# Experts: where the next expert's weights are split, one token chunk earlier on two engines

## The chip, the cores and the metric

One core of one Trainium2 chip. The metric is the device time of one execution in microseconds (us), the median of the runs shown. TensorE (PE) does the matrix products, VectorE (DVE), ScalarE (ACT) and GpSimd (POOL) the elementwise work, and SyncE (SP) issues the DMAs. Each engine works through its own list of instructions in order and waits on semaphores for the others.

## What is computed

Four transformer layers on 2048 tokens of width 128, each an attention part and a feed-forward part. Layers 0, 1 and 3 have a mixture of experts as the feed-forward part. Cut to what matters (layer 3; layer 1 has a ninth, shared expert with weight 1, layer 0 has `relu(x @ w1 + b1) @ w2 + b2` with a hidden width of 512 in place of the gated form with 256):

```
for e in range(E):
    g = silu(xf @ gate_proj_w[e].T)
    u = xf @ up_proj_w[e].T
    y = g * u @ down_proj_w[e].T
    out = out + comb[:, e:e + 1] * y
```

Every expert is computed for every token; `comb` is zero where a token is not routed to the expert.

## The kernel before

`experts_phase` runs the experts of a layer one after the other, and each expert over four chunks of 512 tokens (B = 4, numbered c = 0 to 3). Tokens lie along the free axis. A product in fp32 precision is made of three passes over rounded fp32r operands: high weight times high activation, high times low, low times high (`PASSES`), where the high part is the rounded value and the low part is what the rounding left. So each expert's weights must be split before its first product: VectorE writes the high parts (`split_weights`, the casts of L1250 for the up weights and L1251 for the down weights), GpSimd the low parts (L1329 and L1331). Loaded weights and split weights have two buffers each, indexed by the parity q of the expert.

Order on each engine in step e (expert e's four chunks), once the first expert is over:

- TensorE (`step`, L1146): in chunk c the up products of the **next** chunk (L1133, 12 matmuls), then the down products of chunk c (L1141; 6 matmuls in layers 1 and 3, 12 in layer 0). The next chunk of c = 3 is chunk 0 of expert e + 1, and there `up` first waits for that expert's split (`w_split`, L1125). Down waits for the low part of the hidden chunk (`lo`, L1151) and for the weighting of two chunks before (L1152).
- ScalarE (`chunk`): silu of the gate half (L1200) or relu with bias (L1204), then the rounded high part of the hidden chunk (L1190).
- VectorE (`step`, L1291): in chunk c, `hidden` of the next chunk, that is the gate products (L1258, layers 1 and 3) and the low part of the hidden chunk (L1269), then the weighting of chunk c's down result by the routing weight (L1302). In chunk c = 1, between the two, `split_weights` for expert e + 1; it waits for that expert's load (L1248) and for the down products of expert e - 1 (L1249), which used the same buffer.
- GpSimd (`step`, L1344): in each chunk it adds the weighted result into `acc` (L1352). In chunk c = 2, ahead of that, `split_weights` for expert e + 1, which waits for VectorE's two casts (L1328).
- SP (`step`, L1090): waits for the split of expert e (`w_split`, L1093), loads the weights of expert e + 2 into the staging buffer now free (L1076, L1078), then waits for all additions of step e - 1 and loads the routing row of expert e + 1 (L1087); in layer 0 a bias load follows (L1083).

The product and the addition are tied by `added` too: VectorE may write the weighted chunk into one of two buffers only when the addition of two chunks before is done (L1301). The chunk in which each engine splits is set by one condition each, L1295 on VectorE and L1346 on GpSimd. `following(e, q, i, B - 1)` is the next expert, or nothing at the last one. Experts 0 and 1 are split ahead of the steps, so a layer with 8 experts splits six in its steps, and layer 1 with 9 splits seven.

Of the kernel before, what the change touches and what calls it, by code (L numbers as in the profile page):

```python
# [24 lines left out]
B, T = 4, 512  # L25
# [36 lines left out]
def cols(c):  # L62

    return slice(c * T, (c + 1) * T)
# [946 lines left out]
def experts_phase(nc, g, layer, kind, gate, up_names, down_name, n_experts, ff, gated, b1_name=None,  # L1011
# [14 lines left out]
    with g.sb("w_up", [P, 2, NU, ff], F32) as wu, \  # L1026
# [25 lines left out]
        def experts(eng, step):  # L1052

            with eng.Fori(0, turns) as i:
                step(i * 2 + 1, 1, i)
                step(i * 2 + 2, 0, i + 1)
            for e in range(2 * turns + 1, n_experts):
                step(e, e % 2, e // 2)

        def following(e, q, i, c):  # L1060

            if c + 1 < B:
                return e, q, i, c + 1
            if isinstance(e, int) and e + 1 == n_experts:
                return None
            return e + 1, 1 - q, i + q, 0
# [174 lines left out]
        def _(dve):  # L1241
# [5 lines left out]
            def split_weights(e, q, i):  # L1247
                dve.wait_ge(s[f"load{q}"].sem, s[f"load{q}"].at(w_load * (i + 1)))  # L1248
                dve.wait_ge(s["down"].sem, s["down"].at(B * (e - 1)))  # L1249
                nc.vector.tensor_copy(wup[:, q, 0], wu[:, q]).then_inc(s["w_hi"].sem, 1)  # L1250
                nc.vector.tensor_copy(wdp[:, q, 0], wd[:, q]).then_inc(s["w_hi"].sem, 1)  # L1251
# [9 lines left out]
            def hidden(at):  # L1261
                e, q, i, c = at
                if gated:
                    for t in range(FT):
                        gate_product((e * B + c) * FT + t, c * FT + t, s["lo"], B * FT)
                for t in range(FT):

                    dve.wait_ge(s["hi"].sem, s["hi"].at((e * B + c) * FT + t + 1))
                    nc.vector.tensor_tensor(hid[:, c % 2, 1, t], full[:, (c * FT + t) % 4],  # L1269
                                            f32(hid[:, c % 2, 0, t]), ALU.subtract).then_inc(s["lo"].sem, 1)  # L1270
# [20 lines left out]
            def step(e, q, i):  # L1291
                for c in range(B):
                    if after := following(e, q, i, c):
                        hidden(after)
                    if c == 1 and (after := following(e, q, i, B - 1)):  # L1295
                        split_weights(*after[:3])
                    m = (e - 1) * B + c
                    if c == 0:
                        dve.wait_ge(s[f"comb{q}"].sem, s[f"comb{q}"].at(16 * (i + 1)))
                    dve.wait_ge(s["down"].sem, s["down"].at(B + m + 1))  # L1300
                    dve.wait_ge(s["added"].sem, s["added"].at(m - 1))  # L1301
                    nc.vector.tensor_tensor(wtd[:, c % 2], cb[:, q, cols(c)], dn_ps[:, c % 2], ALU.mult  # L1302
                                            ).then_inc(s["weighted"].sem, 1)
# [5 lines left out]
            for c in range(B):  # L1309
                dve.wait_ge(s["raw0"].sem, s["raw0"].at(c + 1))  # L1310
                ins = nc.vector.tensor_tensor(acc[:, c], acc[:, c], cb[:, 0, cols(c)], ALU.mult)
                if b2_name:
# [3 lines left out]
                    ins = nc.vector.tensor_tensor(acc[:, c], acc[:, c], bias_sum[:, c], ALU.add)  # L1316
                ins.then_inc(s["first"].sem, 1)
            experts(dve, step)

            dve.wait_ge(s["added"].sem, s["added"].at(B * (n_experts - 1)))  # L1320
# [4 lines left out]
        @block.gpsimd  # L1325
        def _(pool):
            def split_weights(e, q, i):
                pool.wait_ge(s["w_hi"].sem, s["w_hi"].at(2 * (e + 1)))  # L1328
                nc.gpsimd.tensor_tensor(wup[:, q, 1], wu[:, q], f32(wup[:, q, 0]), ALU.subtract  # L1329
                                        ).then_inc(s["w_lo"].sem, 1)  # L1330
                nc.gpsimd.tensor_tensor(wdp[:, q, 1], wd[:, q], f32(wdp[:, q, 0]), ALU.subtract  # L1331
                                        ).then_inc(s["w_split"].sem, 1)

            split_weights(0, 0, 0)
            for c in range(B):
                if c == 2:
                    split_weights(1, 1, 0)
                for t in range(FT):
                    pool.wait_ge(s["hi"].sem, s["hi"].at(c * FT + t + 1))
                    nc.gpsimd.tensor_tensor(hid[:, c % 2, 1, t], full[:, (c * FT + t) % 4],  # L1340
                                            f32(hid[:, c % 2, 0, t]), ALU.subtract).then_inc(s["lo0"].sem, 1)
            pool.wait_ge(s["first"].sem, s["first"].at(B))

            def step(e, q, i):  # L1344
                for c in range(B):
                    if c == 2 and (after := following(e, q, i, B - 1)):  # L1346
                        split_weights(*after[:3])
                    m = (e - 1) * B + c
                    pool.wait_ge(s["weighted"].sem, s["weighted"].at(m + 1))

                    pool.wait_ge(s["added"].sem, s["added"].at(m - 3))
                    nc.gpsimd.tensor_tensor(acc[:, c], acc[:, c], wtd[:, c % 2], ALU.add  # L1352
                                            ).then_inc(s["added"].sem, 1)

            experts(pool, step)

    if b2_name:
# [1011 lines left out]
```

## Time and profile before

| what | value |
|---|---|
| time, median of 3 runs | 2035.81 us (2034.82 to 2037.68) |
| the profiled execution | 2035.45 us, of which its span 2033.7 us |
| mean granted clock of TensorE | 0.926 of full speed |
| busy: TensorE, its weight loads | 1776.5 us (87%), 1013.1 us |
| busy: VectorE, ScalarE, GpSimd | 1311.7, 1169.2, 402.1 us |
| steps of the expert phases after the first expert (from the timeline) | about 344 to 488 us (layer 0), 1034 to 1190 us (layer 1), 1886 to 2026 us (layer 3) |

The span runs from the first to the last instruction of the profiled execution. In a timeline, instructions of one kind on one engine are merged into one row with their count (x12); a row gives its start, its length, and in brackets the engine's idle time before it and what ended that. Ends of matmuls are modelled, so starts are compared with starts. PEclk is the granted TensorE clock: 1.00 is 2.4 GHz, 0.50 is 1.2 GHz, and a value between is a window with some of both.

### The profile page before, as it was taken

What the parts mean: (1) busy time and instruction counts of PE and PEld (TensorE: products, weight loads), DVE (VectorE), ACT (ScalarE), POOL (GpSimd) and SP (SyncE); (2) the same over time, 40 slices, a digit from 0 to 9 for tenths busy, and PEclk for the clock granted to TensorE, in tenths of its full rate; (3) what the DMA queues carried; (4) which work ended last, traced back from release to release, by engine and by line L of the source; (5) the groups of instructions that cost most, each with busy time, mean ns of one, the idle gap of its engine ahead of it and who ended that gap; (6) DMA issues with size and microseconds to landing.
All of it is one profiled execution on the core that took longest, in us unless ns stands there. A gap on an engine that the chain in (4) does not pass through costs nothing. (4 is left out here: it accounts for less than half of the span.)

```text
span 2033.7 us, 31425 instructions
## 1 busy us (share of the span) xinstructions
PE 1776.5 (87%) x9938; PEld 1013.1 (50%) x9938; DVE 1311.7 (65%) x2187; ACT 1169.2 (57%) x2095; POOL 402.1 (20%) x398
## 2 busy tenths in 40 slices
PE   5699879998699999999898887999999868988887
PEld 3233346776365555565476743333333225635675
DVE  2788744766356655664467768888888535524776
ACT  3377866776255555555554443777777754254443
POOL 2000014332033322333133430000000000002333
PEclk8699988999599999999799986999999978897998
DMA  2511012110100000000021104000000000000321
GB/s 111 157 36 33 17 32 74 66 58 21 45 5 5 5 2 5 5 2 2 25 100 64 70 14 141 20 19 17 19 19 17 6 0 1 1 0 24 108 77 42
DMA packets 43414, 74.42 MB, mean 37 GB/s; under 512 B 9052, under 2 KB 25108, under 8 KB 39700
## 3 DMA queue, kind: packets, MB, share of 16 engines
q1 hardware_dynamic: 43308, 73.06, 10.9%
q8 instruction: 60, 0.98, 0.2%
q14 instruction: 46, 0.38, 0.1%
HBM read 58.13 MB, written 13.85 MB: 35 GB/s over the span
## 5 line engine op out<-in xcount | busy, mean ns | idle before, releaser
L627 DVE TENSOR_REDUCE neg_max<-scores 128x2 f32<-128x1024 f32 x384 | 459.8, 1223 | 83.3 <-PE scores L688 81.7
L602 ACT ACTIVATE probs<-scoresT 128x512 f32<-128x512 f32 x768 | 416.5, 595 | 166.5 <-PE scoresT L700 159.2
L1133 PE MATMUL up_ps<-h_parts,w_up_parts 128*128 128x512 f32 x1200 | 318.1, 418 | 40.4 <-POOL w_down_parts L1331 31.8
L1133 PEld LDWEIGHTS up_ps<-h_parts,w_up_parts 128*128 128x128 f32 x1200 | 240.4, 202 | 104.7 <-issue 40.2
L1269 DVE TENSOR_TENSOR hidden_parts<-hidden,hidden_parts 128x512 fp32r<-128x512 f32 x232 | 191.1, 844 | 79.7 <-ACT hidden_parts L1190 75.0
L700 PE MATMUL scoresT<-q_stack,k_stack 64*128 64x512 f32 x768 | 194.8, 504 | 39.3 <-ACT probs L602 38.4
L1141 PE MATMUL down_ps<-hidden_parts,w_down_parts 128*128 128x512 f32 x792 | 208.2, 406 | 4.4 <-DVE hidden_parts L1269 4.2
L711 PE MATMUL values<-probs,v_group 128*32 128x512 f32 x1536 | 206.4, 609 | 0.4 <-ACT probs L602 0.4
L700 PEld LDWEIGHTS scoresT<-q_stack,k_stack 64*128 64x128 f32 x768 | 73.0, 187 | 254.9 <-ACT probs L602 236.7
L688 PE MATMUL scores<-k_stack,q_stack 62*128 62x512 f32 x768 | 167.5, 454 | 36.1 <-DVE neg_max L627 14.4
L1671 DVE CUSTOM_DVE_ANT_0 biased<-scores,alibi 128x128 bf16<-128x128 f32 (+3 forms) x256 | 114.7, 485 | 117.0 <-PE scores L1776 116.9
L1190 ACT ACTIVATE hidden_parts<-hidden 128x512 fp32r<-128x512 f32 x264 | 162.6, 631 | 39.9 <-DVE hidden L1258 39.7
L1352 POOL TENSOR_TENSOR acc<-acc,silu_weighted 128x512 f32<-128x512 f32 x88 | 114.0, 1295 | 320.7 <-DVE silu_weighted L1302 320.7
L1141 PEld LDWEIGHTS down_ps<-hidden_parts,w_down_parts 128*128 128x128 f32 x792 | 153.2, 194 | 43.2 <-DVE hidden_parts L1269 3.5
L1600 ACT ACTIVATE probs<-scoresT,alibi 128x512 f32<-128x512 f32 (+3 forms) x256 | 120.9, 524 | 70.6 <-PE scoresT L1797 65.9
L1258 DVE TENSOR_TENSOR hidden<-silu_weighted,up_ps 128x512 f32<-128x512 f32 x136 | 93.0, 687 | 92.7 <-ACT silu_weighted L1200 45.3
L1200 ACT ACTIVATE silu_weighted<-up_ps 128x512 f32<-128x512 f32 x136 | 80.8, 597 | 121.2 <-PE up_ps L1133 121.2
L688 PEld LDWEIGHTS scores<-k_stack,q_stack 62*128 62x128 f32 x768 | 76.9, 197 | 87.6 <-DVE neg_max L627 65.5
L1204 ACT ACTIVATE hidden<-up_ps,b_up 128x512 f32<-128x512 f32 x128 | 87.0, 686 | 37.4 <-PE up_ps L1133 21.1
L1583 POOL TENSOR_TENSOR prob_sums<-probs 128x768 f32<-128x768 f32 x32 | 59.2, 1851 | 181.8 <-ACT probs L1600 181.8
L1810 PE MATMUL values<-probs,v_pair 128*64 128x256 f32 (+3 forms) x512 | 89.7, 451 | 0.0
L1329 POOL TENSOR_TENSOR w_up_parts<-w_up,w_up_parts 128x512 fp32r<-128x512 f32 x25 | 34.4, 1377 | 259.2 <-DVE w_down_parts L1251 259.2
(256 smaller groups left out, 2507.6 us busy)
## 6 DMA issues: line engine op xcount, KB each, us to landing
weights_of<-scratch_comb SPq DMA_DIRECT2D x25, 1024.0 KB, 4.7
q_stack<-scratch_q SPq DMA_DIRECT2D x32, 96.0 KB
k_stack<-scratch_k SPq DMA_DIRECT2D x32, 96.0 KB
scratch_q<-hi SPq DMA_DIRECT2D x12, 256.0 KB, 2.7
scratch_k<-hi SPq DMA_DIRECT2D x12, 256.0 KB, 3.2
q_stack<-max_parts SPq DMA_DIRECT2D x192, 4.0 KB
q_stack<-scratch_q SPq DMA_DIRECT2D x64, 48.0 KB
k_stack<-scratch_k SPq DMA_DIRECT2D x64, 48.0 KB
```

Source lines behind the costliest of these rows:

```text
L602: nc.scalar.activation(probs[:, kt, j], st_ps[:, (TILES * gp + t) % ST_BANKS], ACT.Exp, scale=scale).then_inc(s["exp"].sem, 1)
L627: nc.vector.tensor_reduce(neg_max[:, gp % 2].rearrange("p (h c) -> p h c", h=2)[:, :, u], sc_ps[:, ring_slot(p, name)], X, ALU.max, negate ...
L688: nc.tensor.matmul(sc_ps[:, ring_slot(p, name), h], qs[r, gp, j, qt * P:(qt + 1) * P], ks[r, gp, j], start=True, stop=True).then_inc(s["sc ...
L700: nc.tensor.matmul(st_ps[:, (first + h) % ST_BANKS], ks[half[h], gp, j, kt * P:(kt + 1) * P], qs[half[h], gp, j], start=True, stop=True).t ...
L711: mm = nc.tensor.matmul(o_ps[32 * j:32 * j + 32], vg[:, gp, kt, 32 * j:32 * j + 32], probs[:, kt, j], start=kt == 0, stop=kt == KT - 1)
L1133: mm = nc.tensor.matmul(up_ps[:, n % 4], wup[:, q, w_part, k, t * P:(t + 1) * P], hp[:, h_part, cols(c)], start=w_part + h_part == 0, stop ...
L1141: mm = nc.tensor.matmul(dn_ps[:, c % 2], wdp[:, q, w_part, t], hid[:, c % 2, h_part, t], start=t + w_part + h_part == 0, stop=t == FT - 1 ...
L1190: nc.scalar.activation(hid[:, c % 2, 0, t], full[:, (c * FT + t) % 4], ACT.Copy).then_inc(s["hi"].sem, 1)
L1269: nc.vector.tensor_tensor(hid[:, c % 2, 1, t], full[:, (c * FT + t) % 4], f32(hid[:, c % 2, 0, t]), ALU.subtract).then_inc(s["lo"].sem, 1)
L1352: nc.gpsimd.tensor_tensor(acc[:, c], acc[:, c], wtd[:, c % 2], ALU.add).then_inc(s["added"].sem, 1)
L1600: nc.scalar.activation(probs[:, n % 2, h, kt, kt * P:T], st_ps[:, h, kt * P:T], ACT.Exp, bias=key_bias[:, KT * head + kt:KT * head + kt + ...
L1671: nc.vector.tensor_tensor_reduce(biased[:, h, 0:w], sc_ps[:, h, 0:w], base[:, col:col + w], scale=1.0, scalar=-3e38, op0=ALU.add, op1=ALU. ...
```

## The change

VectorE makes its two casts for the next expert in chunk 0 of a step in place of chunk 1: after the `hidden` of chunk 1 and before the weighting of chunk 0. GpSimd makes the two low parts in chunk 1 in place of chunk 2: after the addition of chunk 0 and before that of chunk 1. Nothing else is changed.

```diff
             def step(e, q, i):
                 for c in range(B):
                     if after := following(e, q, i, c):
                         hidden(after)
-                    if c == 1 and (after := following(e, q, i, B - 1)):
+                    if c == 0 and (after := following(e, q, i, B - 1)):
                         split_weights(*after[:3])
                     m = (e - 1) * B + c
                     if c == 0:
...
             def step(e, q, i):
                 for c in range(B):
-                    if c == 2 and (after := following(e, q, i, B - 1)):
+                    if c == 1 and (after := following(e, q, i, B - 1)):
                         split_weights(*after[:3])
                     m = (e - 1) * B + c
                     pool.wait_ge(s["weighted"].sem, s["weighted"].at(m + 1))
```

## Rows read from the trace of the kernel before

**Rows 1.** The page, costliest groups: line, operation, count; busy us, mean ns; idle before, releaser.

```profile
L1133 PE MATMUL up_ps<-h_parts,w_up_parts 128*128 128x512 f32 x1200 | 318.1, 418 | 40.4 <-POOL w_down_parts L1331 31.8
```

**Rows 2.** Waits in layers 0, 1 and 3: waiter, releaser; total us, times, longest.

```profile
PE up_ps L1133 <- POOL w_down_parts L1331: 6.9, 5, 1.4
...
PE up_ps L1133 <- POOL w_down_parts L1331: 13.2, 7, 2.0
...
PE up_ps L1133 <- POOL w_down_parts L1331: 11.7, 6, 2.0
```

**Rows 3.** Chain of waits, layer 3: start us, us, what.

```profile
1960.09 1.28 POOL w_up_parts L1329
...
1961.37 1.14 POOL w_down_parts L1331
```

**Rows 4.** TensorE's timeline, layer 3, one expert boundary: start us, us, what [idle before].

```profile
1956.40 2.91 PE L1133 MATMUL up_ps<-h_parts,w_up_parts 128*128 128x512 f32 x12
...
1959.14 1.55 PE L1141 MATMUL down_ps<-hidden_parts,w_down_parts 128*128 128x512 f32 x6
...
1962.65 4.60 PE L1133 MATMUL up_ps<-h_parts,w_up_parts 128*128 128x512 f32 x12 [1.95 <-POOL w_down_parts L1331]
...
1967.09 1.56 PE L1141 MATMUL down_ps<-hidden_parts,w_down_parts 128*128 128x512 f32 x6
...
1968.48 2.92 PE L1133 MATMUL up_ps<-h_parts,w_up_parts 128*128 128x512 f32 x12
```

**Rows 5.** The same view, layers 1 and 3: the first and last slow stretch.

```profile
1050.61 4.44 PE L1133 MATMUL up_ps<-h_parts,w_up_parts 128*128 128x512 f32 x12 [1.95 <-POOL w_down_parts L1331]
...
2003.43 4.60 PE L1133 MATMUL up_ps<-h_parts,w_up_parts 128*128 128x512 f32 x12 [1.95 <-POOL w_down_parts L1331]
```

**Rows 6.** The same view, layer 1: a boundary without one.

```profile
1111.74 3.01 PE L1133 MATMUL up_ps<-h_parts,w_up_parts 128*128 128x512 f32 x12 [1.95 <-POOL w_down_parts L1331]
```

**Rows 7.** The same view, layer 0, one expert boundary.

```profile
397.75 2.92 PE L1133 MATMUL up_ps<-h_parts,w_up_parts 128*128 128x512 f32 x12
...
400.51 2.97 PE L1141 MATMUL down_ps<-hidden_parts,w_down_parts 128*128 128x512 f32 x12
...
404.85 3.03 PE L1133 MATMUL up_ps<-h_parts,w_up_parts 128*128 128x512 f32 x12 [1.38 <-POOL w_down_parts L1331]
...
407.72 2.97 PE L1141 MATMUL down_ps<-hidden_parts,w_down_parts 128*128 128x512 f32 x12
...
410.52 2.92 PE L1133 MATMUL up_ps<-h_parts,w_up_parts 128*128 128x512 f32 x12
```

**Rows 8.** Windows of 4 us: busy us per engine, PEclk, DMA share, GB/s.

```profile
400.00:404.00 4.00, 3.48 (x15) 2.46 (x14) 3.33 (x3) 3.35 (x7) 3.98 (x3) 1.00 0.02 1
...
1944.00:1948.00 4.00, 4.00 (x14) 3.19 (x14) 1.52 (x3) 1.47 (x4) 0.70 (x1) 0.73 0.19 58
...
1948.00:1952.00 4.00, 4.00 (x19) 3.26 (x18) 3.12 (x6) 2.24 (x4) 1.30 (x1) 1.00 0.00 0
```

**Rows 9.** Timeline of all engines, layer 3, around the same boundary.

```profile
1951.92 1.48 DVE L1269 TENSOR_TENSOR hidden_parts<-hidden,hidden_parts 128x512 fp32r<-128x512 f32 x2
...
1954.77 1.35 PEld L1141 LDWEIGHTS down_ps<-hidden_parts,w_down_parts 128*128 128x128 f32 x6
...
1957.45 0.42 DVE L1250 CAST w_up_parts<-w_up 128x512 fp32r<-128x512 f32 x1
...
1957.79 0.29 DVE L1251 CAST w_down_parts<-w_down 128x256 fp32r<-128x256 f32 x1
...
1960.21 2.84 DVE L1269 TENSOR_TENSOR hidden_parts<-hidden,hidden_parts 128x512 fp32r<-128x512 f32 x2
```

**Rows 10.** Timeline, layer 0: the low parts of the hidden chunk at a boundary.

```profile
400.67 5.18 DVE L1269 TENSOR_TENSOR hidden_parts<-hidden,hidden_parts 128x512 fp32r<-128x512 f32 x4 [0.81 <-ACT hidden_parts L1190]
```

**Rows 11.** SP's queue, layer 3: the issue of a weight load.

```profile
1942.29 0.33 SPq L1076 DMA_DIRECT2D w_up<-in_L_gate  x1
```

**Rows 12.** TensorE's timeline, layer 1, the first full step.

```profile
1040.10 3.02 PE L1133 MATMUL up_ps<-h_parts,w_up_parts 128*128 128x512 f32 x12 [0.67 <-DVE hidden L1258]
```


## The prediction

> **What bounds the kernel now.** I read the page's costliest groups first. The up products of the experts wait 40.4 us in all, and 31.8 us of that is put down to one instruction, GpSimd's low part of the down weights [rows 1]. The waits taken layer by layer say where: five times in layer 0, seven in layer 1, six in layer 3 [rows 2], that is once per expert boundary, with one boundary of layer 0 (the first) free of it. So 18 of the 19 boundaries have the wait. The chain of waits shows the same place from the other side: ahead of the next expert's first up product stand the two GpSimd instructions, 1.28 and 1.14 us, end to end [rows 3].
>
> Then TensorE's timeline, comparing starts with starts. Inside an expert of layer 3 an up group leads to its down group in 1959.14 - 1956.40 = 2.74 us and a down group to the next up group in 1968.48 - 1967.09 = 1.39 us, so a chunk takes 4.14 us. At the boundary the same two distances are 1962.65 - 1959.14 = 3.51 and 1967.09 - 1962.65 = 4.44 us [rows 4]. So a boundary costs 2.12 us of waiting and, behind it, 1.70 us of slower products. The granted clock tells why: 0.73 in the four us behind the wait and 1.00 in the next four [rows 8], so half of the windows' time there is at 1.2 GHz after TensorE stood still, and the array returns to 2.4 GHz by itself. Not every boundary has such a slow stretch: nine of the thirteen in layers 1 and 3 have one (first and last in [rows 5], four in layer 1, five in layer 3), the others look like [rows 6], where the 12 matmuls take 3.01 us in place of 4.4 to 4.6. In layer 0 the wait is shorter: 404.85 - 400.51 = 4.34 us against 410.52 - 407.72 = 2.80, a loss of 1.54, and the up group then takes 2.87 against 2.76, 0.11 more [rows 7], with the clock at 1.00 through the wait [rows 8].
>
> **The change part by part.** Nothing is added or removed; 19 casts of each kind and 19 pairs of low parts move one chunk earlier.
>
> GpSimd's two instructions move ahead of the addition of chunk 1. They now start behind the addition of chunk 0, one chunk (4.14 us; 5.56 in layer 0) earlier against TensorE's order, while they end only 2.12 us (1.54) too late today. They should end about 2 us (4 in layer 0) ahead of need. Nothing else stands next in line at that place: the other condition of the up group, the gate product of chunk 3, is looked at below.
>
> What this gives back: twelve waits of 2.12 us and one of 1.7 (the last of layer 1, its idle 0.42 shorter), 27.1 us; nine slow stretches at 1.70, 15.3 us; four short ones at 0.1, 0.4 us; layer 0's five at 1.54 + 0.11, 8.3 us. Together **51 us**.
>
> What it costs. The casts are 0.42 and 0.29 us [rows 9], and on VectorE they are moved past the weighting of chunk 0 and the `hidden` of chunk 2. That is 0.7 us in a chunk of the same form as the one that they leave, where VectorE has room today, so I count nothing for them in the steady steps. If that room were gone, 0.7 us per boundary would be 13 us. In the first full step of layers 1 and 3 VectorE is still behind: TensorE waits 0.67 us for it at 1040.10 [rows 12]. There the casts come ahead of work that is late already; the bounds are 0 and 0.7 + 1.4 us per layer (casts, and the longer low parts of the next paragraph), and I take 0.5 for each, 1.0 us, nearer to zero since no wait follows in that step's next chunk today.
>
> The low parts of the hidden chunk (L1269) are what GpSimd's instructions run into. In a quiet chunk the two take 1.48 us and end at 1953.40; the weight load of the down group that needs them starts at 1954.77, 1.37 us of room. Beside GpSimd's pair they take 2.84 us, 1.36 us more [rows 9]. Today the chunk hit is chunk 3, whose down products come behind the stalled up group, so nobody sees it. After the change it is chunk 2, whose down products come on time: the room is used up to the last hundredth. In layer 0 the four take 5.18 us and end 405.85 - 397.75 = 8.10 us after their up group began [rows 7, 10], and the down group is due at 2.76 + 2.80 + 2.76 = 8.32, its weight load about 0.2 earlier: again level. So a new wait, of the down group on L1269, is born at zero length. Bounds: 0, and 0.9 us, if VectorE's pair stood behind both of GpSimd's instructions (1.28 + 1.14 + 1.48 = 3.90 us from 1960.09, against 2.96 today [rows 3, 9]). I take 0.05, as the interleaving should repeat that of the row; 19 times that is 1.0 us, the upper bound 17 us.
>
> The rows show one engine's instruction slowed to nearly twice its length while the other's runs. The Trainium skill (SBUF — State Buffer, "Who interferes with whom") says that a VectorE instruction with two SBUF inputs and a GpSimd instruction that reads SBUF exclude each other, and the second to start is blocked until the first ends. By that rule the order of starts decides: one blocked turn agrees with the row, two would give the 17 us bound and a saving of 32 us in place of 49.
>
> Queued behind the longer low parts on VectorE are the weighting of chunk 1, which TensorE needs only two chunks later, and the first gate product of chunk 3, which the next expert's first up group needs. Counted from the start of chunk 2's up group the low parts end at 6.65 (1963.05 - 1956.40), then come a weighting and a gate product of 0.7 each, so 8.0 (an estimate from these rows); the up group's weight load is due at 2 x 4.14 - 0.2 = 8.1. It holds, by a tenth. On GpSimd the addition of chunk 1 comes later by 2.4 us; VectorE's weighting of chunk 3 waits for it, two chunks on, and has more than 4 us. On SP the next load is released a chunk earlier and the waits behind it stay where they are; the load that the cast needs is issued nearly two experts before (1942.29 [rows 11]), and the DMA share is zero by 1948 [rows 8], so it has landed nine us before even today's cast at 1957.45.
>
> Sum: 51 - 1.0 - 1.0 = 49 us. The profiled execution took 2035.45 us, so 1986.5; it stands 0.4 under the median of the runs shown, so **1987 us**.
>
> **The rivals.** (1) The new wait on the low parts is real: VectorE falls behind both GpSimd instructions, 0.2 to 0.9 us per boundary. For it: no room is left at all, and the order of two starts 0.12 us apart (1960.09 and 1960.21) decides. Against it: the same neighbours start in the same order today. Time 1991 to 2003.
>
> (2) The clock falls anyway: the slow stretches come from something other than the standstill, and only the waits return. Saving 27.1 + 8.3 - 2 = 33, time 2002. Against it: they come only directly behind waits, and layer 0 runs at 1.00 through its waits [rows 8].
>
> (3) The wait was not GpSimd's alone, and something else is late at the same point (the gate product of chunk 3, say, held up by 2 us): the change does nothing, 2035. The tenth of room above speaks for it a little; no row shows such a delay.
>
> (4) Slower: the cast, now earlier, stands on VectorE waiting for a load that has not landed, and holds the weighting, gate products and low parts queued behind it, so that TensorE stops in mid-expert. Its price is the lateness beyond about 1.4 us of room; it decides from 1.4 + 51 / 19 = 4.1 us of lateness at each boundary; with 6 us late, 19 x 4.6 - 51 makes +36, 2072 us. Against it: the nine us above.
>
> **How the numbers follow.** Forecast as summed: 0.74, alone 1982 to 1991; the lower end is the 51 us in full and two more slow stretches elsewhere that no longer come (1.7 each, such as one behind another wait). Rival 1: 0.13. Rival 2: 0.07. Rival 3: 0.03. Rival 4: 0.03. The range reaches from 1982 to 2003, the far end of rivals 1 and 2. About 0.2% (4 us) is what a measurement of this kernel can tell from no change: faster 0.94, same 0.03, slower 0.03.
>
> **What would show it.** Right: the 31.8 us group of waits on L1331 is gone; expert periods of 4 x 4.14 = 16.6 us in layers 1 and 3 and 22.2 in layer 0; PEclk at 1.00 through the steps; L1269 in pairs of 2.8 us now beside chunk 2. The small cost shows as waits of TensorE's down group on L1269 of under 0.1 us, rival 1 as longer ones. Rival 2 shows as 4.4 us up groups without a wait ahead of them, rival 3 as the old wait under another releaser, rival 4 as VectorE idle ahead of L1250 with a DMA as releaser. The forecast is wrong if the time is above 2003 us or if a new wait of half a us or more stands at each boundary.

## The result, and the profile after

The changed kernel takes 1984.68 us (median of 4 runs, 1981.55 to 1990.71) against 2036.7 us for the kernel before (2034.82 to 2037.68): a ratio of 0.9749, 95% interval 0.9725 to 0.9774. The forecast was 1987 us. The profiled execution took 1984.45 us with a span of 1982.7, which is 51.0 us less than the span of before.

First the page, the group that answers to [rows 1], and from the list of waits the two largest that are left to TensorE's up and down products in the whole program (waiter, releaser: total us, times, longest):

```profile
L1133 PE MATMUL up_ps<-h_parts,w_up_parts 128*128 128x512 f32 x1200 | 303.0, 403 | 8.9 <-DVE hidden L1258 5.8
```

```profile
PE up_ps L1133 <- DVE hidden L1258: 5.8, 4, 2.1
...
PE down_ps L1141 <- DVE hidden_parts L1269: 4.1, 4, 1.9
```

The idle time ahead of the up products fell from 40.4 to 8.9 us, and GpSimd's L1331 is no releaser any more; the three rows of [rows 2] have no successor. What is left stands in the first expert and the first step of a layer.

TensorE's timeline over an expert boundary of layer 3, as in [rows 4] (the up group at 1937.50 is the next expert's):

```profile
1933.35 2.91 PE L1133 MATMUL up_ps<-h_parts,w_up_parts 128*128 128x512 f32 x12
1936.09 1.57 PE L1141 MATMUL down_ps<-hidden_parts,w_down_parts 128*128 128x512 f32 x6
1937.50 2.92 PE L1133 MATMUL up_ps<-h_parts,w_up_parts 128*128 128x512 f32 x12
1940.26 1.56 PE L1141 MATMUL down_ps<-hidden_parts,w_down_parts 128*128 128x512 f32 x6
1941.66 2.91 PE L1133 MATMUL up_ps<-h_parts,w_up_parts 128*128 128x512 f32 x12
```

Down to up is 1.41 us where it was 3.51, and up to down 2.76 where it was 4.44. The boundary looks like any other chunk. The windows of 4 us over the same place, columns as in [rows 8]:

```profile
1932.00:1936.00 4.00, 4.00 (x19) 3.14 (x17) 3.66 (x5) 2.28 (x5) 3.33 (x3) 1.00 0.04 14
1936.00:1940.00 4.00, 4.00 (x19) 3.30 (x18) 3.90 (x7) 2.26 (x5) 1.45 (x2) 1.00 0.00 0
```

TensorE is busy without a break and the granted clock is 1.00. GpSimd and VectorE at that boundary, as in [rows 3, 9], one chunk earlier in TensorE's order:

```profile
1932.89 1.30 POOL L1329 TENSOR_TENSOR w_up_parts<-w_up,w_up_parts 128x512 fp32r<-128x512 f32 x1
1933.01 2.87 DVE L1269 TENSOR_TENSOR hidden_parts<-hidden,hidden_parts 128x512 fp32r<-128x512 f32 x2
...
1934.15 1.18 POOL L1331 TENSOR_TENSOR w_down_parts<-w_down,w_down_parts 128x256 fp32r<-128x256 f32 x1
```

The low parts of the weights end at 1935.33, 2.2 us ahead of the up group that needs them. The low parts of the hidden chunk still run beside them, now in chunk 2, and end at 1935.88, 0.21 us before the down group that needs them starts.

Where the time came from, measured from the start of the first step's first up group to the start of the last down group of a layer, in us (the same for the kernels of the experiments). In the kernel before these stretches run from 334.77 to 499.64, from 1034.98 to 1186.92 and from 1886.81 to 2022.65 us; the 344 to 488 us that the table of times before the prediction gives for layer 0 are too narrow:

| kernel | layer 0 | layer 1 | layer 3 |
|---|---|---|---|
| before | 164.87 | 151.94 | 135.84 |
| the change | 156.79 | 130.59 | 114.74 |
| casts moved alone | 159.44 | 142.31 | 124.78 |
| low parts moved alone | 156.66 | 130.44 | 114.60 |
| low parts in chunk 0 | 156.16 | 131.17 | 114.58 |
| down low part late | 156.10 | 139.80 | 122.28 |
| a third instruction | 161.84 | 131.05 | 114.68 |
| the change again | 156.75 | 131.28 | 114.73 |
| low parts in chunk 0 again | 156.68 | 130.47 | 114.59 |

For the change that is 8.1 + 21.35 + 21.1 = 50.5 us of the 51.0. The rest of the program took 1581.0 us before and 1580.5 after; in the nine profiles it lies between 1579.8 and 1588.8, so that the two agree there to half a microsecond is luck, and the table says more than the medians.

### The profile page after: what moved, and what is told of

It is laid out like the page before. It is cut to its first block and busy times, and to the rows that moved or that the text cites. A ratio compares the mean times of both kernels' runs of the same rounds, so it can differ in the third digit from the quotient of the medians.

```text
span 1982.7 us, 31425 instructions
## 1 busy us (share of the span) xinstructions
PE 1758.3 (89%) x9938; PEld 1000.6 (50%) x9938; DVE 1310.6 (66%) x2187; ACT 1170.2 (59%) x2095; POOL 406.4 (20%) x398
## 5 line engine op out<-in xcount | busy, mean ns | idle before, releaser
L1133 PE MATMUL up_ps<-h_parts,w_up_parts 128*128 128x512 f32 x1200 | 303.0, 403 | 8.9 <-DVE hidden L1258 5.8
L1133 PEld LDWEIGHTS up_ps<-h_parts,w_up_parts 128*128 128x128 f32 x1200 | 232.0, 194 | 64.7 <-DVE hidden L1258 8.1
L1269 DVE TENSOR_TENSOR hidden_parts<-hidden,hidden_parts 128x512 fp32r<-128x512 f32 x232 | 192.1, 855 | 68.1 <-ACT hidden_parts L1190 63.3
L1329 POOL TENSOR_TENSOR w_up_parts<-w_up,w_up_parts 128x512 fp32r<-128x512 f32 x25 | 35.1, 1404 | 258.0 <-DVE w_down_parts L1251 258.0
```

Of the source, the lines that this page charges most:

```text
L1133: mm = nc.tensor.matmul(up_ps[:, n % 4], wup[:, q, w_part, k, t * P:(t + 1) * P], hp[:, h_part, cols(c)], start=w_part + h_part == 0, stop ...
```

## The experiments

**Half of the change: the casts alone.** GpSimd's condition stays as before.

```diff
                     if after := following(e, q, i, c):
                         hidden(after)
-                    if c == 1 and (after := following(e, q, i, B - 1)):
+                    if c == 0 and (after := following(e, q, i, B - 1)):
                         split_weights(*after[:3])
```

> Half of the change: VectorE's casts in chunk 0, GpSimd's low parts left in chunk 2. Theory (the end of GpSimd's pair is what TensorE waits for, and the pair stands behind the addition of chunk 1): GpSimd's start moves only by as much as the weighting of chunk 1 does once the casts are out of its way, 1957.99 - 1957.45 = 0.54 us in layers 1 and 3 and about 0.7 in layer 0, so the 18 waits stay, each shorter by that: about 1.4 us in layers 1 and 3 and 0.7 in layer 0. That alone is 13 x 0.54 + 5 x 0.7 = 10.5 us, so 2025. If the slow stretches depend on the length of the wait (the one wait of 1.53 us had none behind it), up to nine of them go too, 15 us: 2010. Rival (the casts' place on VectorE is what bound): all of it comes back, 1985. Rival (nothing but GpSimd's place counts): 2036.

Measured: 2010.15 us (2007.46 to 2012.58), ratio 0.9862 (0.9841 to 0.9883). The wait for GpSimd and a boundary of layer 3 in its timeline:

```profile
PE up_ps L1133 <- POOL w_down_parts L1331: 19.8, 18, 1.7
```

```profile
1904.25 1.56 PE L1141 MATMUL down_ps<-hidden_parts,w_down_parts 128*128 128x512 f32 x6
1907.24 3.01 PE L1133 MATMUL up_ps<-h_parts,w_up_parts 128*128 128x512 f32 x12 [1.43 <-POOL w_down_parts L1331]
1910.09 1.56 PE L1141 MATMUL down_ps<-hidden_parts,w_down_parts 128*128 128x512 f32 x6
```

All 18 waits are still there. In layers 1 and 3 eleven are 1.42 or 1.43 us long in place of 1.95, the first of layer 1 is 1.71 and the last 0.99; in layer 0 five are 0.28 in place of 1.38. Not one of them has a slow stretch behind it: up to down is 2.85 us. The weighting of chunk 1 and its addition, in the kernel before, where the up group of chunk 3 starts at 1956.40:

```profile
1957.99 0.68 DVE L1302 TENSOR_TENSOR silu_weighted<-weights_of,down_ps 128x512 f32<-128x512 f32 x1
...
1958.83 1.30 POOL L1352 TENSOR_TENSOR acc<-acc,silu_weighted 128x512 f32<-128x512 f32 x1 [3.38 <-DVE silu_weighted L1302]
```

and here, where it starts at 1901.51:

```profile
1902.57 0.68 DVE L1302 TENSOR_TENSOR silu_weighted<-weights_of,down_ps 128x512 f32<-128x512 f32 x1
...
1903.41 1.30 POOL L1352 TENSOR_TENSOR acc<-acc,silu_weighted 128x512 f32<-128x512 f32 x1 [2.31 <-DVE silu_weighted L1302]
```

Counted from the up group, both come 0.53 us earlier. So the casts had held back the weighting of chunk 1, hence its addition, hence GpSimd's pair, by half a microsecond. In layer 0 a wait lost 1.1 us, more than the 0.7 expected: there GpSimd's L1329 now starts ahead of VectorE's low parts of the hidden chunk and takes 1.30 us in place of 1.75. The steps of the table are 26 us shorter. About 12 us of that are the shorter waits themselves, 14 us the slow stretches that no longer come.

**The other half: the low parts alone.** VectorE's condition stays as before.

```diff
-                    if c == 2 and (after := following(e, q, i, B - 1)):
+                    if c == 1 and (after := following(e, q, i, B - 1)):
                         split_weights(*after[:3])
                     m = (e - 1) * B + c
                     pool.wait_ge(s["weighted"].sem, s["weighted"].at(m + 1))
```

> The other half: GpSimd's low parts in chunk 1, VectorE's casts left there too. The low parts then wait for the casts alone (end about 1958.1 in the timeline of before) and for no addition: 1.28 + 0.73 us later they end near 1960.2, just when the up group is due (1959.14 + 1.40 = 1960.5, its weight load 0.2 earlier). Theory: the wait shrinks to 0 to 0.3 us, the slow stretches go, and the time is that of the full change or up to 4 us more: 1984 to 1989; L1269 is no longer slowed beside L1329 and L1331. Rival (the low parts must start a whole chunk earlier to gain): 2010 or more.

Measured: 1983.76 us (1982.89 to 1990.15), ratio 0.9747 (0.9726 to 0.9768): the whole gain, with no wait on L1331. The engines at a boundary of layer 3:

```profile
1917.72 1.29 POOL L1329 TENSOR_TENSOR w_up_parts<-w_up,w_up_parts 128x512 fp32r<-128x512 f32 x1 [2.71 <-DVE w_down_parts L1251]
...
1918.97 0.74 POOL L1331 TENSOR_TENSOR w_down_parts<-w_down,w_down_parts 128x256 fp32r<-128x256 f32 x1
...
1919.67 1.30 POOL L1352 TENSOR_TENSOR acc<-acc,silu_weighted 128x512 f32<-128x512 f32 x1
...
1919.77 2.35 DVE L1269 TENSOR_TENSOR hidden_parts<-hidden,hidden_parts 128x512 fp32r<-128x512 f32 x2
```

GpSimd's pair now waits for the casts themselves (its releaser is L1251) and for no addition. Beside VectorE's gate products L1331 takes 0.74 us where it took 1.18 beside L1269. It is the addition behind it that now slows L1269 (2.35 us). What counted was that the pair stood behind the addition of chunk 1; where the casts stand adds nothing once that is mended.

**The low parts one chunk earlier still.** The change, with GpSimd's condition at chunk 0.

```diff
-                    if c == 1 and (after := following(e, q, i, B - 1)):
+                    if c == 0 and (after := following(e, q, i, B - 1)):
                         split_weights(*after[:3])
                     m = (e - 1) * B + c
                     pool.wait_ge(s["weighted"].sem, s["weighted"].at(m + 1))
```

> The full change with GpSimd's low parts one chunk earlier still, in chunk 0 ahead of the addition of chunk 0, so that they start as soon as the casts end. Theory: no wait is left to win, so the time is that of the change; only the starts of the down group beside the slowed L1269, 0.02 to 0.04 us late at 19 places, come back: 0 to 1 us less, 1983 to 1985. Rival (the zero room of L1269 against the down products costs something that the starts do not show): 3 us or more less than the change.

Measured: 1990.08 us (1986.49 to 1992.8), ratio 0.9766 (0.9749 to 0.9784): 5 us over the change, the wrong way, while its profiled execution has the same steps to within 0.6 us and the two ratios' intervals overlap. It was run again, beside the change itself:

> The low parts in chunk 0 once more. Its first runs had a median 5 us over the change's, though its profile shows the steps of layers 1 and 3 at 131.2 and 114.6 us and layer 0 within 0.6. Theory (the spread of runs): beside the change on one chip the two medians lie within 3 us of each other. Rival (GpSimd's pair directly behind the casts costs something in most runs): 4 to 6 us over the change again.

> The changed kernel itself, beside the next two on one chip, to see how far its own executions lie apart. Theory: they spread over some 8 us as before (1981.6 to 1990.7), by slow stretches of TensorE's clock outside the expert steps, and the median is 1985 within 3; the expert steps of layers 1 and 3 repeat to a tenth of a us (130.6 and 114.7 from the first up group of the steps to the last down group).

Measured side by side: the change 1988.27 us (1983.94 to 1989.37), ratio 0.975 (0.9734 to 0.9765); the low parts in chunk 0 1987.23 us (1983.74 to 1992.34), ratio 0.9743 (0.9729 to 0.9757). The two are the same, and the 5 us were spread. The change itself came out 0.3 us above the 1985 within 3 that was expected. Its steps of layer 3 repeated (114.73 us), those of layer 1 did not (131.28 us against 130.59): the wait of 2.05 us ahead of their first up group was followed by slow products this time and not the first time. Part of where it lies can be seen in the two profiled executions (1985.24 and 1992.34 us). The router's first product of layer 0, which stands ahead of every edited instruction, starts at 284.80 us in the first:

```profile
284.80 6.35 PE L844 MATMUL router_ps<-gate_w_keep,h_keep 128*128 128x8 f32 x32 [3.00 <-PEq L153]
```

and at 291.05 us in the second:

```profile
291.05 1.14 PE L844 MATMUL router_ps<-gate_w_keep,h_keep 128*128 128x8 f32 x9 [3.01 <-PEq L153]
```

So 6.25 of the 7.1 us between these two executions had arisen before the first expert, in code that is the same in both.

**The down weights' low part left late.** The change, with L1331 split off and kept in chunk 2 (`split_down` issues it alone; its definition is left out here).

```diff
-                    if c == 1 and (after := following(e, q, i, B - 1)):
-                        split_weights(*after[:3])
+                    if c == 1 and (after := following(e, q, i, B - 1)):
+                        split_weights(*after[:3], down=False)
+                    if c == 2 and (after := following(e, q, i, B - 1)):
+                        split_down(*after[:3])
```

> The full change, but the low part of the down weights is made in chunk 2 (where before has it) and only that of the up weights in chunk 1. TensorE's wait for the split is back, shorter: behind the addition of chunk 1 stands one instruction of 0.73 us (1.3 in layer 0) in place of two. Theory (the slow stretch comes only behind a long wait): waits of 0.6 to 0.7 us at the 13 boundaries of layers 1 and 3, none in layer 0, no slow stretch: 13 x 0.65 = 8.5 us over the change, 1993. Rival (any wait at the boundary sets the clock down, or the slow stretch has another cause): nine to thirteen slow stretches of 1.7 us as well, 2008 to 2015.

Measured: 2003.21 us (2001.53 to 2005.57), ratio 0.9831 (0.981 to 0.9851). The wait (the instruction has moved to L1335) and a boundary of layer 3:

```profile
PE up_ps L1133 <- POOL w_down_parts L1335: 14.0, 14, 1.1
```

```profile
1916.35 1.56 PE L1141 MATMUL down_ps<-hidden_parts,w_down_parts 128*128 128x512 f32 x6
1918.94 3.00 PE L1133 MATMUL up_ps<-h_parts,w_up_parts 128*128 128x512 f32 x12 [1.04 <-POOL w_down_parts L1335]
1921.77 1.56 PE L1141 MATMUL down_ps<-hidden_parts,w_down_parts 128*128 128x512 f32 x6
```

The mechanism was the expected one, no slow stretch at a boundary, but the wait is 1.04 us and not 0.65: the low part of the up weights in chunk 1 makes L1269 there take 2.33 us, so the weighting and addition of chunk 1 come later, and the down weights' low part takes 1.18 us beside the next L1269. The fourteenth wait is 0.89 us at the first boundary of layer 0, where none was expected. With starts compared, the boundary loses 2.59 - 1.40 = 1.19 us from down to up and 0.09 behind it; thirteen such make 16.6 us, and the table's layers 1 and 3 are 16.75 us longer than the change's. The rival's 2008 us and more is excluded.

**A third GpSimd instruction.** The change, with the down weights' low part written once more, between the two, into a buffer that nobody reads (the buffer and the semaphore's final count are left out here).

```diff
+                pool.wait_ge(s["w_lo"].sem, s["w_lo"].at(2 * e + 1))
+                nc.gpsimd.tensor_tensor(spare[:], wd[:, q], f32(wdp[:, q, 0]), ALU.subtract
+                                        ).then_inc(s["w_lo"].sem, 1)
                 nc.gpsimd.tensor_tensor(wdp[:, q, 1], wd[:, q], f32(wdp[:, q, 0]), ALU.subtract
                                         ).then_inc(s["w_split"].sem, 1)
```

> The change with a third GpSimd instruction between the two low parts (the down weights' low part written once more, into a buffer that nobody reads; 0.73 us in layers 1 and 3, 1.3 in layer 0). Theory (the two engines take turns, one instruction each): in layers 1 and 3 VectorE's two low parts of the hidden chunk still stand behind two GpSimd instructions, so they take 2.9 us as before and the down group starts as it did: steps of 130.6 and 114.7 us unchanged. In layer 0, with four of them, one more is held for 1.3 us, and the down group of that chunk is 1.1 us late at six boundaries: 6 to 7 us over the change, 1991. Rival (the engines share the bandwidth while both run): the pairs of layers 1 and 3 grow too, by 0.3 to 0.7 us each, 4 to 9 us more: 1995 to 2000. Rival (GpSimd keeps its turn and VectorE waits for all of its instructions): 1.3 us and more at each of the 19, 2009 or more.

Measured: 1991.92 us (1989.11 to 1993.56), ratio 0.9774 (0.9758 to 0.979). A boundary of layer 3 and one of layer 0 (VectorE's low parts are L1270 here, the down products L1142):

```profile
1937.57 1.30 POOL L1330 TENSOR_TENSOR w_up_parts<-w_up,w_up_parts 128x512 fp32r<-128x512 f32 x1
1937.69 2.87 DVE L1270 TENSOR_TENSOR hidden_parts<-hidden,hidden_parts 128x512 fp32r<-128x512 f32 x2
...
1938.95 1.06 POOL L1333 TENSOR_TENSOR spare<-w_down,w_down_parts 128x256 fp32r<-128x256 f32 x1
1939.98 1.19 POOL L1335 TENSOR_TENSOR w_down_parts<-w_down,w_down_parts 128x256 fp32r<-128x256 f32 x1
...
394.08 6.30 DVE L1270 TENSOR_TENSOR hidden_parts<-hidden,hidden_parts 128x512 fp32r<-128x512 f32 x4 [0.81 <-ACT hidden_parts L1191]
...
400.51 1.66 PE L1142 MATMUL down_ps<-hidden_parts,w_down_parts 128*128 128x512 f32 x6 [0.87 <-DVE hidden_parts L1270]
```

In layer 3 VectorE's pair still takes 2.87 us, although GpSimd has three instructions there in place of two, and the steps are 114.68 us against 114.74. In layer 0 the four take 6.30 us in place of 5.2, and at five of the six boundaries the down group waits 0.87 us; at the first the up group waits 0.89 us for GpSimd instead. The layer's steps are 5.05 us longer. So the engines take turns, one instruction each: each of VectorE's waits for at most one of GpSimd's. Neither sharing nor a turn kept by GpSimd fits the unchanged 2.87 us. The Trainium skill's rule (SBUF — State Buffer, "Who interferes with whom") agrees, read as applying to each instruction: the second to start is held for the whole of the first. That the one held then has its turn, ahead of the next on the other engine, is what this run shows. It rests on the profile and not on the medians: 1991.92 us is 7.2 us over the first set of the change's runs and 3.65 over the second.

## Why the prediction was right

The forecast of 1987 us stands 2 us over the median measured, and 1 us under that of the second set of runs (1988.27). That closeness is in part luck, since executions of the changed kernel lie up to 9 us apart; what bears the forecast out is that the time came back at the places named, in the sizes named.

**What bounds, and what it gives back.** The 51 us of waits and slow stretches came back: 8.1 us in layer 0 (8.3 forecast), 42.45 in layers 1 and 3 (42.8 forecast). The 1.70 us per slow stretch, read at one boundary, held for all nine, though the up groups take 4.21 to 4.61 us and not 4.4 to 4.6: in layer 1 up to 0.44 us of it falls on the down group behind. The two halves alone show the cause: with GpSimd's pair early the gain is whole, with it behind the addition of chunk 1 the 18 waits stay.

**The slow stretches.** That they come from the standstill was the least proven step, and rival 2 stood on it. With the waits gone the clock is 1.00 at the boundaries. Better still, casts alone kept the 18 waits and shortened them, and no boundary had a slow stretch; so a wait alone does not do it; at these boundaries its length counts. In the changed kernel TensorE is busy for 120.00 of the 120 us from 1036 to 1156 us, at a clock of 1.00.

**Casts at nothing.** Right in the steady steps. Moved alone, they gained through the weighting behind them; moved on top of the low parts, they leave the steps 0.13 to 0.15 us per layer longer (the table's rows of the change and of the low parts alone).

**First steps, 1.0 us.** Too much: in layer 1 the second up group of the steps waits 0.59 us for VectorE where it waited 0.67, and from the first step's first up group to the down group of chunk 2 it is 11.99 us against 12.12. Behind the casts VectorE ran the two gate products of chunk 2 back to back (1.28 us from 1034.25), which took up the delay. In layer 3 the same stretch, with slow products in its first chunk, is 12.76 us against 12.77.

**The new wait on L1269, 0.05 us at 19 places.** The interleaving repeated itself, 2.87 us against 2.84. In the boundary chunk of layer 3 down to up is 1.41 us against 1.40. In layer 0 it is 2.84 (374.29 to 377.13) against 2.80. That is 0.01 to 0.04 us each, under half a microsecond in all where I took 1.0. Rival 1 needed VectorE to stand behind both of GpSimd's instructions; the third instruction shows that it does not. How narrow this was the same run shows too: one more turn in layer 0, and the down group waits 0.87 us. (By the prediction's own terms the 17 us bound would have left a saving of 51 - 1 - 17 = 33 us, not 32.)

**Rivals 3 and 4.** No other wait came in the place of the old one. No cast in the steps waited for a load; the slower case was not provoked, so its price remains an estimate.

## What to carry to other kernels

A wait on another engine is shortened best by asking what stands ahead of the awaited instruction on its own queue: here two instructions moved past one addition, on the engine with the lowest load, were worth 2.5%. A short standstill of TensorE can cost nearly twice its length, through the clock behind it (2.12 + 1.70 us here), so shortening it, by half a microsecond in layers 1 and 3 and by one in layer 0, brought half of the whole gain. When an instruction on a shared resource is moved, look up what it will now slow, and compare that with the room there, to the hundredth.

## What the runs showed of the hardware

At the expert boundaries the clock fell only behind the longer waits. In the kernel before, nine of twelve boundary waits of 1.95 us were followed by products at 1.2 GHz; the one of 1.53 us, the thirteen of 0.99 to 1.71 us with the casts alone, and the thirteen of 0.58 to 1.14 us with the late down part were not. What decides between 1.71 and 1.95 us, and why three of the twelve were spared, was not tried. Length does not decide alone. In layer 1 a wait of 2.05 us ahead of the first step was followed by full speed in six of the nine profiles, in layer 3 the same wait in none. In layer 0's first step the clock fell behind a wait of 1.26 or 1.27 us in all nine, where TensorE had last done the bias products in place of the dense stream; the granted clock is 0.50 behind it and the up group takes 4.60 us, as here in the kernel before:

```profile
334.77 4.60 PE L1133 MATMUL up_ps<-h_parts,w_up_parts 128*128 128x512 f32 x12 [1.26 <-ACT hidden L1204]
```

Executions of one kernel lie some 10 us apart (1981.55 to 1990.71 for the change, 2031.43 to 2042.13 for nine of the kernel before), more than the 5 us by which two versions had seemed to differ; in the two profiles compared, most of that had arisen in the first 290 us.
